# Graph attention in an eight-core kernel: raw turned x against centred weights, neighbour scores read back from DRAM, a setup of masks and weights alone

## The chip, the cores and the metric

The kernel runs on all eight cores of one Trainium2 chip. Every core executes the same program; they don't exchange data. The attention and Mamba stages are computed in full by each core, the later stages for 64 of the 512 nodes only. The metric is the device time in microseconds of the slowest core.

## What is computed

x holds 16 batches of 512 nodes with 128 features, adj a sparse 512x512 mask that includes the diagonal. Four residual blocks follow one another: graph attention, a Mamba-2 block, an Euler-integrated graph ODE and a mixture of experts. The change lies in the first:

```
h   = layernorm(x)                    # mean and variance over 128 features
Wh  = h @ W
s1, s2 = Wh @ a[:128], Wh @ a[128:]
e   = s1[:, :, None] + s2[:, None, :]
e   = where(e >= 0, e, 0.2 * e);  e = where(adj == 0, -inf, e)
x   = x + softmax(e, axis=-1) @ Wh
```

The Mamba block starts from the layernorm of the new x; its step widths dt are a product of that with four columns of `L0_ffn_W_in`.

## The kernel before

P = 128 partitions, B = 16 batches, T = 4 tiles of 128 nodes a batch. The stages run one after another, each in a block of its own with a barrier at its end: `setup` (0 to some 25 us), `attention` (to 212 us), `mamba`, `own_ode`, `experts`. Within a block each engine follows its own list of instructions, and semaphores order them across engines. The order of the work is that of these lists, written out by hand.

`setup`: SP issues the loads of adj, of the 64 columns `own`, of all 16 batches of x (`load_x`, 512 runs of 512 bytes each) and of four weights needed soon. POOL makes the masks. DVE scales adj to the Laplacian `L` and makes `NEGM` (-1e30 where there is no edge), and computes the layernorm statistics of batches 0 to 5. PE multiplies the own columns by L once (`own_power(1)`), and turns and multiplies small weights: `WEXT` is [W, W a1], `WA2B` holds W a2 in 128 equal columns, `WF` is the product of the two output weights.

`attention`: for batch b POOL's `norm(b)` makes the normalized h, PE's `transposes(b)` turns it, ACT's `keep_ht(b)` copies it to SBUF. PE's `project(b)` multiplies it by WA2B, which gives s2 of every node in all 128 partitions of the PSUM bank `gat_b_s2` (the trace calls it gat_b_s), and by WEXT, which gives Wh and s1; `keep_wh(b)` on DVE and ACT copies these to the ring `WH` of four. DVE's `mask(b)` adds s2 and NEGM and keeps the row maximum; `tops(b)` makes the exponent's bias. ACT's `leaky(b, t)` and `exp(b, t)` make the probabilities, PE's `turn(b, t)` turns them, `evacuate(b, t)` copies them to SBUF (t = 1 on DVE, the others on ACT), PE's `mix(b, t)` multiplies by Wh, and DVE's `update(b)` adds the result to x. Then comes the second layernorm: `stats`, `means` and `keep` on DVE, the reciprocal root on POOL, `norm2` on DVE, `transposes2` on PE, `keep_ht2` on ACT, `step_products` (dt) on PE and `keep_dt` on DVE. `own_rows` multiplies the own columns by L again, in six halves in iterations 4, 5, 7, 8, 10 and 11.

All of this is pipelined over a loop of 19 iterations. Iteration b holds turn, evacuate and mix of batch b, exp of b + 1, keep_wh, mask and leaky of b + 2, the transposes and projection of b + 3, the x statistics of b + 5 (`x_stats`, from batch 6), update of b - 1, norm2 and transposes2 of b - 2, the dt products of b - 3. In an iteration PE runs: turn 0, turn 1, step_products, own_rows, mix 0, turn 2, mix 1, transposes, turn 3, mix 2, project, transposes2, mix 3. DVE runs: evacuate, keep_dt, keep_wh, four masks, update, tops, x_stats, norm2, stats, means, keep. SP issues the weights of the later stages (`load_later`) at the start of the block.

A float32 product of 128 columns is two matmul instructions in the trace, a transpose is one.

## Time and profile before

| what | value |
|---|---|
| time, median of 3 runs | 702.73 us (702.27 to 745.86) |
| the profiled execution's time | 705.0 us |
| its span, slowest core (6) | 703.3 us |
| spans of all cores | 693.0 to 703.3 us |
| busy, PE / DVE / ACT / POOL | 617.8 / 543.8 / 460.9 / 408.2 us |
| mean granted TensorE clock, core 6 | 0.938 |

The span is from the first to the last instruction of a core. Busy times are sums over all stages. For a change in one stage its own timeline counts: which instruction waits, for what, and what is queued behind it. A number in square brackets behind a statement names the group of rows below that carries it.

### The profile page before, as it was taken

Reading aid. Unit: us, or ns where it says so; the run is one execution under the profiler, and the core shown is the slowest. Engines: PE = TensorE matmul, PEld = TensorE weight load, DVE = VectorE, ACT = ScalarE, POOL = GpSimd, SP = SyncE. Lnnn points to the kernel's source line nnn. Section 1 sums busy time; section 2 is a strip of 40 time slices with the busy share of each in tenths; the row PEclk is TensorE's granted clock in tenths of the full one; section 3 lists DMA queues with packets and bytes.
Section 4 is the critical chain, followed back from the end, with each engine's and each line's share of the span. In section 5 each row is a group of like instructions: output and inputs, shape, how many; then the busy total and the mean of one; then the engine's idle time right before and its main releaser. Section 6 shows DMA issues by size and latency. Waiting matters only on the chain. (4 is left out here: it accounts for less than half of the span.)

```text
span 703.3 us, 13818 instructions; the slowest of 8 cores (693.0 to 703.3 us)
## 1 busy us (share of the span) xinstructions
PE 617.8 (88%) x3959; PEld 530.4 (75%) x3959; DVE 543.8 (77%) x1561; ACT 460.9 (66%) x944; POOL 408.2 (58%) x574
## 2 busy tenths in 40 slices
PE   3579999999976989999999999999987979987884
PEld 3368998989864778888888888888874567875562
DVE  5338979777757678999999999999964667724896
ACT  1188887878827678888888888888842223405572
POOL 3622554451331378888888998888895452401452
PEclk9989999999976699999999999999995989998898
DMA  7720000000000000000000000000000000000001
GB/s 193 188 73 1 1 1 2 1 1 1 1 1 24 5 9 11 11 11 10 11 12 10 11 12 10 12 11 11 9 1 0 1 0 2 1 0 1 1 1 30
DMA packets 21290, 12.24 MB, mean 17 GB/s; under 512 B 5048, under 2 KB 19360, under 8 KB 21216
## 3 DMA queue, kind: packets, MB, share of 16 engines
q1 hardware_dynamic: 19584, 11.10, 6.3%
q8 instruction: 33, 0.54, 0.3%
q10 hardware_dynamic: 1632, 0.27, 0.2%
q14 instruction: 41, 0.34, 0.2%
HBM read 8.47 MB, written 0.79 MB: 13 GB/s over the span
## 5 line engine op out<-in xcount | busy, mean ns | idle before, releaser
L1235 DVE SCALAR_TENSOR_TENSOR mb_conv<-mb_b_proj,conv_w,mb_conv 128x511 f32<-128x511 f32 (+1 forms) x141 | 104.2, 743 | 7.2 <-ACT mb_conv L1028 4.6
L581 PE MATMUL gat_b_o<-gat_wh,gat_probs_t 128*128 128x128 f32 x512 | 72.1, 285 | 4.8 <-ACT gat_probs_t L669 4.3
L922 PEld LDWEIGHTS mb_b_y<-mb_xdt,mb_seg_exp 128*128 128x128 f32 x512 | 68.8, 195 | 3.6
L1187 POOL TENSOR_TENSOR mb_y_gated<-mb_y,mb_z 128x256 f32<-128x256 f32 x64 | 51.7, 808 | 33.7 <-DVE mb_y L1285 32.7
L581 PEld LDWEIGHTS gat_b_o<-gat_wh,gat_probs_t 128*128 128x128 f32 x512 | 65.4, 200 | 6.2 <-ACT gat_probs_t L669 6.1
L922 PE MATMUL mb_b_y<-mb_xdt,mb_seg_exp 128*128 128x64 f32 x512 | 65.4, 272 | 0.0
L1247 DVE TENSOR_TENSOR mb_seg_exp<-mb_seg_exp,mb_xh 128x512 f32<-128x512 f32 x64 | 56.2, 879 | 5.9 <-ACT mb_seg_exp L1061 5.9
L1168 POOL TENSOR_TENSOR mb_xdt<-mb_xh,dt 128x256 f32<-128x256 f32 x64 | 40.6, 634 | 24.6 <-ACT mb_xh L1073 17.3
L1061 ACT ACTIVATE mb_seg_exp<-mb_b_seg 128x512 f32<-128x512 f32 x64 | 38.3, 598 | 18.4 <-PE mb_b_seg L887 17.5
L1170 POOL TENSOR_TENSOR mb_xd<-mb_xh,d_wide 128x256 f32<-128x256 f32 x64 | 48.0, 751 | 0.0
L654 ACT ACTIVATE gat_leaky<-gat_masked,gat_wh 128x512 f32<-128x512 f32 x64 | 45.5, 716 | 2.1
L1750 ACT ACTIVATE ode_z_turned<-ode_b_z 128x512 f32<-128x512 f32 x16 | 9.6, 597 | 56.1 <-PE ode_b_z L91 56.1
L937 PE MATMUL mb_b_yt<-mamba_w_out_lin,mb_yt 128*128 128x128 f32 x256 | 43.9, 296 | 2.6 <-ACT mb_yt L1078 2.6
L663 ACT ACTIVATE gat_probs<-gat_leaky,gat_exp_bias 128x512 f32<-128x512 f32 x64 | 45.5, 714 | 0.0
L1169 POOL TENSOR_TENSOR mb_xw<-mb_xh,dt_decay_out 128x256 f32<-128x256 f32 x64 | 45.3, 708 | 0.0
L1835 POOL TENSOR_TENSOR ex_hw<-ex_r,router_wide 128x512 f32<-128x512 f32 x16 | 24.8, 1551 | 35.2 <-ACT ex_r L1947 21.2
L432 DVE CUSTOM_DVE_ANT_0 gat_masked<-gat_b_s,neg_mask 128x512 f32<-128x512 f32 x64 | 40.2, 684 | 5.2 <-PE gat_b_s L559 5.2
L1078 ACT ACTIVATE mb_yt<-mb_b_yt 128x256 f32<-128x256 f32 x64 | 24.1, 376 | 27.9 <-PE mb_b_yt L931 27.9
L390 POOL TENSOR_TENSOR rstd<-rstd,minus_half 128x4 f32<-128x4 f32 x10 | 10.5, 1046 | 53.1 <-DVE rstd L476 53.1
L405 POOL TENSOR_TENSOR X<-X,b_lin_wide 128x512 f32<-128x512 f32 x16 | 20.3, 1270 | 35.1 <-DVE mamba_h L502 33.9
L937 PEld LDWEIGHTS mb_b_yt<-mamba_w_out_lin,mb_yt 128*128 128x128 f32 x256 | 36.4, 200 | 5.3 <-ACT mb_yt L1078 4.1
L1194 POOL TENSOR_TENSOR mb_rms<-mb_rms,minus_half 128x1 f32<-128x1 f32 x64 | 38.1, 595 | 3.8 <-ACT mb_square L1087 3.6
(333 smaller groups left out, 1988.4 us busy)
## 6 DMA issues: line engine op xcount, KB each, us to landing
X<-in_x SPq DMA_DIRECT2D x16, 256.0 KB, 6.3
mb_ct<-mb_xbc SPq DMA_DIRECT2D x16, 128.0 KB, 2.2
seg_rows_in<-cum_rows SPq DMA_DIRECT2D x128, 2.0 KB
adj<-in_adj SPq DMA_DIRECT2D x4, 256.0 KB, 4.8
w<-in_L_ffn_W SPq DMA_DIRECT2D x2, 512.0 KB
seg_rows_in<-cum_rows SPq DMA_DIRECT2D x64, 4.0 KB
w<-in_L_ffn_Wo SPq DMA_DIRECT2D x1, 512.0 KB
out<-ex_out SPq DMA_DIRECT2D x2, 256.0 KB, 2.4
```

What stands on the lines that cost most here:

```text
L432: dve.tensor_tensor_reduce(ZM[u][:, t, :], b_s2[:, :], m.NEGM[:, t, :], 1.0, 3 * NEG, ALU.add, ALU.max, TOP[u][:, t:t + 1]).then_inc(S("ma ...
L581: mm = pe.matmul(b_o[u][:, t * P:(t + 1) * P], PT[t % 2][:, s, :], WH[b % RING][:, s, 0:128], start=(s == 0), stop=(s == T - 1))
L654: act.activation(V[:, t, :], ZM[u][:, t, :], ACT.Prelu, bias=WH[b % RING][:, t, 128:129], alpha=LEAK)\
L663: act.activation(PS[u][:, t, :], V[:, t, :], ACT.Exp, bias=BIAS[u][:, 1, t:t + 1], accum_out=SUM[b % RING][:, t:t + 1]).then_inc(S("exped" ...
L922: mm = pe.matmul(bank[:, HD * h:HD * h + HD], ES[q % 4][:, h, :], XDT[q % 2][:, HD * h:HD * h + HD], start=True, stop=True)
L937: mm = pe.matmul(b_yt[:, 256:384], YT[q % 2][:, g, :], m.WF[:, g, :], start=(g == 0), stop=(g == 1))
L1168: pool.tensor_tensor(heads(XDT[k][:, :]), xh, over_heads(m.DTS, q), ALU.mult).then_inc(S("x_scaled"), 1)
L1169: pool.tensor_tensor(heads(XW[k][:, :]), xh, over_heads(m.DD, q), ALU.mult).then_inc(S("x_scaled"), 1)
L1170: pool.tensor_tensor(heads(XD[q % 3][:, :]), xh, m.DH[:, :].unsqueeze(2).broadcast_to([P, HEADS, HD]), ALU.mult).then_inc(S("x_scaled"), 1)
L1187: pool.tensor_tensor(YG[q % 2][:, 0:INNER], Y[q % 2][:, :], ZS[b % 2][:, c, :], ALU.mult).then_inc(S("y_ready"), 1)
L1235: op = dve.scalar_tensor_tensor(out=dst, in0=bank_of(b, k)[:, 0:N - back], scalar=m.CW[:, g, 3 - back:4 - back], in1=dst, op0=ALU.mult, op ...
L1247: dve.tensor_tensor(es, es, XH[q % 3][:, 320:448].unsqueeze(1).broadcast_to([P, HEADS, P]), ALU.mult).then_inc(S("m_ready"), 1)
```

## The change

The layernorm in front of attention moves behind the projection. Since (x - mean) rstd W = rstd (x (W - column means of W)), PE multiplies raw x, loaded already turned (`in_x_turned`, 16 batches of 128x512, made on the host), with centred weights, and `keep_wh` scales the rows by rstd.

- Removed: `norm` on POOL, `transposes` on PE, `keep_ht` on ACT, the product with `WA2B`, and the extra copy of the statistics in `keep`.
- `WEXT` has 130 columns, [W, W a1, W a2] minus their column means. `keep_wh` is a multiply on DVE, and two activations on ACT in place of one.
- s2 is column 129 of `WH`. SP stores it to a DRAM row for each batch (512 elements of 4 bytes), waits for it to land, and loads it into all 128 partitions (256 KB) of one of two SBUF tiles `S2`, from which `mask` reads.
- x is loaded from a host layout with 2 KB a partition. Setup loads adj and a few batches; in attention SP loads x and turned x of batch b + 4 behind the scores of batch b, then up to three of the later weights.
- Setup keeps masks, W, a and alpha. The Laplacian, NEGM, the output weights and all x statistics are in attention. `own_rows` runs eight halves, in iterations 1, 2, 4, 5, 7, 8, 10 and 11, in a bank of its own, and no longer waits for `keep_dt`.
- On PE `project(b + 3)` stands behind turn 1, ahead of `step_products`; on DVE `keep_wh(b + 3)` stands behind `keep_dt`, ahead of the masks of b + 2.

```diff
+def load_x(sp, m, IN, b):
+    sp.dma_start(m.X[:, b * N:(b + 1) * N], IN["x_rows"][b]).then_inc(m.x_loaded[b // 2], 16)
+
+
+def load_xt(sp, m, IN, b):
+    sp.dma_start(m.XT[b % 4][:, :], IN["x_turned"][b]).then_inc(m.xt_loaded[b % 4], 16)
...
+                load_xt(sp, m, IN, 0)
+                load_x(sp, m, IN, 0)
+                load_x(sp, m, IN, 1)
+                load_xt(sp, m, IN, 1)
                 for t in range(T):
-                    sp.dma_start(ADJ[:, t, :], IN["adj"][t * P:(t + 1) * P, :]).then_inc(S(f"adj_loaded{t}"), 16)
...
+                    sp.dma_start(m.NEGM[:, t, :], IN["adj"][t * P:(t + 1) * P, :]).then_inc(m.adj_loaded, 16)
+                load_x(sp, m, IN, 2)
+                load_xt(sp, m, IN, 2)
+                load_x(sp, m, IN, 3)
...
+                dve.wait_ge(S("weights_loaded"), 16 * 2)
+                dve.tensor_copy(WRAW[:, 0:128], W0[:, :]).then_inc(S("w_raw"), 1)
+                dve.wait_ge(S("small_products"), 1)
+                dve.tensor_copy(WRAW[:, 128:130], b_small[:, 0:2]).then_inc(S("w_raw"), 1)
+                dve.wait_ge(S("w_sums"), 1)
+                dve.scalar_tensor_tensor(out=m.WEXT[:, :], in0=b_small[:, 256:386], scalar=-1.0 / P, in1=WRAW[:, :],
+                                         op0=ALU.mult, op1=ALU.add)
...
+                def s2_rows(b):
+                    sp.wait_ge(S("wh_ready0"), b + 1)
+                    sp.wait_ge(S("wh_ready1"), b + 1)
+                    sp.dma_start(m.s2[b].rearrange("(t p) -> p t", p=P), WH[b % RING][:, :, 129]).then_inc(S("s2_stored"), 16)
+                    sp.wait_ge(S("s2_stored"), 16 * (b + 1))
+                    wait(sp, S("masked"), (b - 1) * T)
+                    sp.dma_start(S2[b % 2][:, :], wide(m.s2[b], N)).then_inc(S(f"s2_loaded{b % 2}"), 16)
+
+                load_xt(sp, m, IN, 3)
+                sp.dma_start(m.RT[:, :, 0, :], IN["own"].rearrange("(t p) f -> p t f", p=P)).then_inc(S("own_loaded"), 16)
+                later = later_loads(m, IN)
+                n = 0
+                for b in range(B):
+                    s2_rows(b)
+                    if b == 0:
...
+                    if b + 4 < B:
+                        load_x(sp, m, IN, b + 4)
+                        load_xt(sp, m, IN, b + 4)
+                    while b and n < len(later) and n < 3 * b:
+                        dst, src = later[n]
+                        sp.dma_start(dst, src).then_inc(m.later_loaded, 16)
+                        n += 1
+                sp.wait_ge(m.later_loaded, 16 * len(later))
...
                 def keep_wh(b):
                     dve.wait_ge(S("wh_product"), b + 1)
+                    dve.wait_ge(S("x_rstd"), b + 1)
                     wait(dve, S("mixed"), (b - RING + 1) * T)
-                    dve.tensor_copy(WH[b % RING][:, 0:2, :], b_wh[0][:, 0:260].rearrange("p (t n) -> p t n", t=2)[:, :, 0:129])\
+                    dve.tensor_tensor(WH[b % RING][:, 0:2, :], b_wh[0][:, 0:260].rearrange("p (t n) -> p t n", t=2),
+                                      m.RSTD[:, b * T:b * T + 2].unsqueeze(2).broadcast_to([P, 2, 130]), ALU.mult)\
                        .then_inc(S("wh_ready0"), 1)
 
                 def mask(b, ts):
                     u = b % 2
-                    dve.wait_ge(S("s2_ready"), b + 1)
+                    dve.wait_ge(S(f"s2_loaded{u}"), 16 * (b // 2 + 1))
                     for t in ts:
                         wait(dve, S("leaky_made"), (b - 2) * T + t + 1)
-                        dve.tensor_tensor_reduce(ZM[u][:, t, :], b_s2[:, :], m.NEGM[:, t, :], 1.0, 3 * NEG, ALU.add,
+                        dve.tensor_tensor_reduce(ZM[u][:, t, :], S2[u][:, :], m.NEGM[:, t, :], 1.0, 3 * NEG, ALU.add,
                                                  ALU.max, TOP[u][:, t:t + 1]).then_inc(S("masked"), 1)
...
+                x_stats(0)
+                x_stats(1)
+                keep_wh(0)
+                for t in range(T):
+                    laplacian(t)
+                keep_wh(1)
+                no_edges()
+                for t in range(T):
+                    diagonal(t)
+                dve.wait_ge(S("mask_known"), 1)
+                mask(0, range(T))
+                tops(0)
+                x_stats(2)
+                keep_wh(2)
+                mask(1, range(T))
+                tops(1)
+                out_weights()
+                x_stats(3)
+                x_stats(4)
+                dve.wait_ge(S("soon_loaded"), 16 * 4)
                 dve.tensor_copy(DTB16[:, :].rearrange("p (t h) -> p t h", t=T),
-                                m.DTB[:, :].unsqueeze(1).broadcast_to([P, T, HEADS]))
-                for b in range(2):
-                    mask(b, range(T))
-                    keep_wh(b)
-                    tops(b)
+                                m.DTB[:, :].unsqueeze(1).broadcast_to([P, T, HEADS])).then_inc(S("dt_bias"), 1)
                 for b in range(B + 3):
                     if b < B:
                         evacuate(b, 1)
+                    if b == 3:
+                        dve.wait_ge(S("dt_bias"), 1)
                     if 3 <= b < B:
                         keep_dt(b - 3)
+                    if b + 3 < B:
+                        keep_wh(b + 3)
                     if b + 2 < B:
-                        keep_wh(b + 2)
                         mask(b + 2, range(T))
                     if 1 <= b <= B:
                         update(b - 1)
...
-                def transposes(b):
-                    wait(pe, S("ht_ready"), b)
-                    wait(pe, S("dt_raw"), b - 5)
-                    wait(pe, S("own_copied"), sum(k <= b - 3 for k in OWN_HALVES))
-                    for t in range(T):
-                        pe.wait_ge(S("h_ready"), b * T + t + 1)
-                        mm = pe.transpose(b_turn[:, t * P:(t + 1) * P], H[b % 2][:, t, :], m.IDENT[:, :])
-                    mm.then_inc(S("h_turned"), 1)
-
                 def project(b):
-                    u = b % 2
-                    pe.wait_ge(S("ht_ready"), b + 1)
-                    wait(pe, S("masked"), b * T)
-                    pe.matmul(b_s2[:, :], m.WA2B[:, :], HTS[u][:, :], start=True, stop=True).then_inc(S("s2_ready"), 1)
+                    pe.wait_ge(m.xt_loaded[b % 4], 16 * (b // 4 + 1))
                     wait(pe, S("wh_ready0"), b)
                     wait(pe, S("wh_ready1"), b)
                     for t in range(T):
                         at = 130 * (t % 2)
-                        mm = pe.matmul(b_wh[t // 2][:, at:at + 129], HTS[u][:, t * P:(t + 1) * P], m.WEXT[:, :],
+                        mm = pe.matmul(b_wh[t // 2][:, at:at + 130], m.XT[b % 4][:, t * P:(t + 1) * P], m.WEXT[:, :],
                                        start=True, stop=True)
                     mm.then_inc(S("wh_product"), 1)
...
+                project(0)
+                project(1)
+                pe.wait_ge(m.out_w_loaded, 16 * 3)
+                for g in range(2):
+                    mm = pe.transpose(b_own[:, 128 * g:128 * g + 128], m.WO[:, g, :], m.IDENT[:, :])
+                mm.then_inc(S("wo_turned"), 1)
+                project(2)
+                pe.wait_ge(S("wo_copied"), 1)
+                for g in range(2):
+                    mm = pe.matmul(b_own[:, 256 + 128 * g:384 + 128 * g], WOT[:, 128 * g:128 * g + 128], m.WL[:, :],
+                                   start=True, stop=True)
+                mm.then_inc(S("wf_product"), 1)
                 for b in range(B + 3):
                     if b < B:
                         turn(b, 0)
                         turn(b, 1)
+                    if b + 3 < B:
+                        project(b + 3)
                     if 3 <= b:
                         step_products(b - 3)
                     if b in OWN_HALVES:
-                        pe.wait_ge(S("dt_raw"), b - 2)
                         own_rows(OWN_HALVES[b])
                     if b < B:
                         mix(b, 0)
                         turn(b, 2)
                         mix(b, 1)
-                    if b + 3 < B:
-                        transposes(b + 3)
-                    if b < B:
                         turn(b, 3)
                         mix(b, 2)
-                    if b + 3 < B:
-                        project(b + 3)
                     if 2 <= b <= B + 1:
...
                 def keep_wh(b):
                     act.wait_ge(S("wh_product"), b + 1)
+                    act.wait_ge(S("x_rstd"), b + 1)
                     wait(act, S("mixed"), (b - RING + 1) * T)
-                    act.activation(WH[b % RING][:, 2:4, :], b_wh[1][:, 0:260].rearrange("p (t n) -> p t n", t=2)[:, :, 0:129], ACT.Copy)\
-                       .then_inc(S("wh_ready1"), 1)
+                    for t in (2, 3):
+                        q, at = b * T + t, 130 * (t - 2)
+                        mm = act.activation(WH[b % RING][:, t, :], b_wh[1][:, at:at + 130], ACT.Identity, scale=m.RSTD[:, q:q + 1])
+                    mm.then_inc(S("wh_ready1"), 1)
```

## Rows read from the trace of the kernel before

**Rows 1.** The page's first line: the slowest core's span, all cores' range.

```profile
span 703.3 us, 13818 instructions; the slowest of 8 cores (693.0 to 703.3 us)
```

**Rows 2.** A stretch: length, PE, PEld, DVE, ACT, POOL busy, clock, DMA, GB/s.

```profile
70.20:198.00 127.80, 124.06 (x1009) 116.34 (x1009) 103.43 (x469) 101.14 (x222) 55.65 (x80) 0.99 0.01 1
```

**Rows 3.** Timeline of PE: start us, duration us, line, output and inputs, count.

```profile
51.08 1.02 PE L559 MATMUL gat_b_s<-gat_ht,gat_wa_wide 128*128 128x512 f32 x2
51.94 1.05 PE L564 MATMUL gat_b_wh<-gat_w_ext,gat_ht 128*128 128x129 f32 x8
...
53.73 1.04 PE L572 MATMUL gat_b_pt<-ident,gat_probs 128*128 128x128 f32 x8
...
71.20 1.04 PE L572 MATMUL gat_b_pt<-ident,gat_probs 128*128 128x128 f32 x8
...
103.04 1.04 PE L572 MATMUL gat_b_pt<-ident,gat_probs 128*128 128x128 f32 x8
103.92 0.95 PE L599 MATMUL gat_b_turn<-mamba_in_w,mamba_HT 128*128 128x4 f32 x8
...
111.05 1.00 PE L593 MATMUL gat_b_turn<-ident,mamba_h 128*128 128x128 f32 x4
...
114.88 2.00 PE L609 MATMUL gat_b_turn<-own_rows_turned,L 128*128 128x64 f32 x16 [0.27 <-DVE dt_raw L507]
...
157.33 1.04 PE L572 MATMUL gat_b_pt<-ident,gat_probs 128*128 128x128 f32 x8
...
177.53 1.04 PE L572 MATMUL gat_b_pt<-ident,gat_probs 128*128 128x128 f32 x8
```

**Rows 4.** Timeline of DVE, iteration 6 and the start of 7.

```profile
104.12 0.69 DVE L452 COPY gat_probs_t<-gat_b_pt 128x512 f32<-128x512 f32 x1 [1.85 <-PE gat_b_pt L572]
...
104.91 0.17 DVE L507 TENSOR_TENSOR dt_raw<-gat_b_turn,dt_bias_wide 128x16 f32<-128x16 f32 x1
...
109.29 0.86 DVE L470 BATCH_NORM_STATS2 gat_x_stats<-X 128x6 f32<-128x128 f32 x4
...
110.56 1.11 DVE L502 TENSOR_SCALAR mamba_h<-X,mean_var,rstd 128x128 f32<-128x128 f32 x4
...
112.90 0.34 DVE L96 TENSOR_SCALAR mean_var<-gat_mean_var 128x8 f32<-128x8 f32 x1
...
113.86 0.69 DVE L452 COPY gat_probs_t<-gat_b_pt 128x512 f32<-128x512 f32 x1 [0.54 <-PE gat_b_pt L572]
```

**Rows 5.** Timeline of all engines, from setup to the first mix.

```profile
14.58 10.79 SPq L188 DMA_DIRECT2D X<-in_x  x10
...
18.24 0.42 PE L274 MATMUL setup_turn<-ident,gat_w 128*128 128x128 f32 x1
...
21.70 0.60 DVE L326 TENSOR_SCALAR mamba_w_out_lin<-setup_small,mamba_norm_w 128x128 f32<-128x128 f32 x2
...
26.17 5.19 POOL L398 TENSOR_SCALAR gat_h<-X,minus_mean,rstd 128x128 f32<-128x128 f32 x12 [3.85 <-POOLq L110]
...
44.25 2.08 PE L581 MATMUL gat_b_o<-gat_wh,gat_probs_t 128*128 128x128 f32 x8 [3.43 <-ACT gat_probs_t L669]
```

**Rows 6.** DMA issues, 0 to 240 us: count, KB each, us to landing.

```profile
X<-in_x SPq DMA_DIRECT2D x16, 256.0 KB, 6.3
...
cum_rows<-mb_seg_exp SPq DMA_DIRECT2D x4, 64.0 KB, 1.6
...
alpha<-in_L_gnn_alpha_train ACTq DMA_DIRECT2D x1, 2.0 KB, 4.2
gat_a<-in_L_gnn_a ACTq DMA_DIRECT2D x1, 1.0 KB, 6.0
```

**Rows 7.** Groups of instructions: line, count, busy us, mean ns, idle before.

```profile
L1247 DVE TENSOR_TENSOR mb_seg_exp<-mb_seg_exp,mb_xh 128x512 f32<-128x512 f32 x64 | 56.2, 879 | 5.9 <-ACT mb_seg_exp L1061 5.9
...
L654 ACT ACTIVATE gat_leaky<-gat_masked,gat_wh 128x512 f32<-128x512 f32 x64 | 45.5, 716 | 2.1
...
L432 DVE CUSTOM_DVE_ANT_0 gat_masked<-gat_b_s,neg_mask 128x512 f32<-128x512 f32 x64 | 40.2, 684 | 5.2 <-PE gat_b_s L559 5.2
```

257 lines of the change are left out of this document (97 added, 160 removed).

## The prediction

> **What bounds the kernel now.** I read the span line first, then the busy time by stretch, and then the timelines of PE and DVE over single attention iterations. The slowest core takes 703.3 us and the fastest 693.0 [rows 1]. The change touches only setup and attention, the first 212 us, so I let everything behind stand. From 70.2 to 198 us PE is busy 124.06 of 127.80 us [rows 2]. The reader should distrust this: modelled PE ends overlap stalls, and iterations differ.
>
> Attention iteration b begins where `turn(b, 0)` starts. The PE timeline shows iteration 1 at 53.73, 3 at 71.20, 11 at 157.33, 13 at 177.53 [rows 3]. The DVE timeline shows `evacuate` starting at 104.12 in iteration 6 and at 113.86 in iteration 7, a period of 9.74 us, with 0.54 us of DVE idle before the second, but 1.85 us before the first, which follows an iteration with `own_rows` [rows 4]. So iterations without `own_rows` are not limited by PE's work. Their ring is: DVE `evacuate` at 104.12, through masks, update, x statistics, to `norm2` at 110.56 (6.44 us); PE's `transposes2`, waiting for it, at 111.05 (+0.49); then those transposes, mix 3 and two turns until the next evacuation at 113.86 (+2.81) [rows 3, 4]. PE work removed elsewhere does not shorten this ring.
>
> **The loop, part by part.** From PE go, each batch, one 128x512 product (`gat_b_s`, 51.08 to 51.94: 0.86 us) and four transposes (the eight of two turns start at 103.04 and end with the next group at 103.92, so four take 0.44): 1.30 us [rows 3]. POOL loses `norm`, ACT `keep_ht`; neither is in the ring. ACT gains one pass of `keep_wh`, likewise covered: busy 101.14 of 127.80 us [rows 2], it has about 2 us of slack an iteration. DVE loses the 128x8 copy (112.90, 0.35 with its gap) behind `norm2` [rows 4]; that only lengthens DVE's idle time. `keep_wh` on DVE becomes a multiply of the same 260 elements; I charge nothing, as it stays one pass from PSUM.
>
> Added to the ring is a wait. In iteration 6 the step products start at 103.92, directly behind two turns, and `keep_dt` starts at 104.91, just behind both them and the evacuation [rows 3, 4]. After the change PE puts `project(b + 3)` before `step_products(b - 3)`, while DVE still takes `keep_dt(b - 3)` before `keep_wh` and all four masks. The four projections cost the same as a mix: from 51.94 to 53.73 there are one of each, so 0.89 [rows 3]. `keep_dt` starts 0.89 late; behind it queue masks, update and `norm2`, and PE waits for that. Ring: 9.74 + 0.89 = 10.63 us. Bounds: 9.4 if masks from SBUF save some 0.06 each and the wait is partly absorbed, 10.9 if the multiply is slower by a quarter microsecond.
>
> `own_rows` costs PE 2.00 us (114.88) [rows 3], some 1.9 without overlap. PE before `transposes2` then does two turns 0.88, project 0.89, step 1.0, own 1.9, three mixes 2.7 and two turns 0.88: 8.25 us, less than the 8.90 at which the ring lets `transposes2` start (8.01 now, 103.04 to 111.05, plus 0.89). So `own_rows` is free there. Two more halves of it enter the loop (iterations 1 and 2).
>
> Sum for the loop: iterations 3 to 10 take 157.33 - 71.20 = 86.13 now and 8 x 10.63 = 85.0 afterwards: -1.1. Iterations 11 and 12 take 20.20 now; without x statistics (109.29 to 110.56) the ring is 1.27 shorter [rows 4], 9.36, and the one with `own_rows` 9.5: 18.9, -1.3. Iterations 1 and 2 take 17.47; the second stays on its ring, the first gains own rows on PE (0.88 + 0.89 + 1.9 + 4.5 = 8.2 against 8.0): +0.3. Iterations 13 to 18 have no projection and keep their times: 0. Loop: **-2.1 us**.
>
> **The start.** Setup now ends late because SP issues all sixteen `X` loads in it; the last group is issued from 14.58 for 10.79 us, to 25.37, and attention's first work is at 26.17 [rows 5]. DVE's last setup instruction, from 21.70, ends at 22.3. After the change SP has eleven 128-row loads, each 256 KB, and the block ends with the weights. `gat_a` now lands 6.0 us after issue [rows 6]; issued second, at 1.3, it is there at 7.3. Its chain of transpose, copy, product, copy, column sums and centring is like that from 18.24 to 22.3, which also has the output weights: I take 3 us, and 0.8 for the alpha chain behind it. Attention can start at about 12 (bounds 10 and 15).
>
> It can't mix at once. Two x statistics, rstd and `keep_wh(0)` bring the s2 column at about 15. The store is 512 elements of 4 bytes; nearest rows are `alpha`, the same shape inbound under load, 4.2 us, and `cum_rows` stores, whole rows without load, 1.6 [rows 6]. I take 4.2 in the start, with loads of 3.4 MB ahead of it. The read-back is 256 KB, between 1.6 and `X`'s 6.3 [rows 6]: I take 2.5. With issues, the first mask is at 22.5. Then SP must issue four soon loads and two x loads before the second store: its mask comes at about 28.5. Before iteration 0 can mix, ACT runs four leaky and three exp passes (0.716 each, 5.0 together [rows 7]; with the first mask's 0.6, the sums' read-out, some 0.5, and an evacuation of 0.6, 6.7 us). Mixing begins at 35.2 against 44.25 [rows 5]. DVE meanwhile does masks, `out_weights`, two x statistics, the last of which needs `x` 5, issued behind the second read-back: about 35.5, level with ACT. Iteration 0 after that has no transposes and has its projection done: about 7.8 us to `turn(1, 0)` where there are 9.5 now, at 43.0 against 53.73. Start: **-10.7 us** (bounds -6 and -14: the two round trips by 1.6 + 1.6 or by 6.3 + 6.3, of which ACT's and DVE's other work covers a part).
>
> **The masks' operand.** They read the scores from PSUM and the mask from SBUF now, at 684 ns; both lie in SBUF afterwards. A 128x512 `TENSOR_TENSOR` with two SBUF inputs takes 879 ns on average in a later stage [rows 7]. I take 684, hence 0: POOL is busy 55.65 of 127.80 us in this stage with `norm` [rows 2], which it loses, and what is left for it waits for the x statistics and `norm2`, later in the iteration than the masks. The other end is 4 x 0.195 = 0.78 us in each of the ten rings of iterations 3 to 12, +7.8. The rule that speaks against the change is of the Trainium skill, "SBUF — State Buffer", section SBUF: two separate sides: a VectorE operation with two SBUF inputs and a GpSimd operation that reads SBUF shut each other out, one waiting for the other's whole instruction. By that rule the sum would be the 7.8 higher if the two met, and as the row of the later stage is an average over such meetings, the trace does not contradict it.
>
> **In the loop the round trip is covered.** `keep_wh(b + 3)` ends some 3.6 us into an iteration of 10.63; its mask comes at 3.2 in the next: 10.2 us for both issues (0.9) and both landings. 4.2 + 2.5 + 0.9 = 7.6. Even with `X`'s 6.3 it is 11.4, 1.2 late. SP between has two x loads and three later ones, some 2.5 us. If the cover is gone, each microsecond is paid in about 13 iterations.
>
> **Sum:** 703.3 - 10.7 - 2.1 = 690.5 of span. The median of the runs, 702.73, is 0.6 below this span (the profiled execution itself took 705.0): **690.0 us**.
>
> **Rivals.**
> - *Work, not the ring.* If keep_dt's wait is absorbed and buffers let engines run ahead, an iteration costs the larger of PE's work (7.75, with own rows 9.65) and DVE's (9.2 - 0.35 = 8.85): iterations 3 to 10 take 5 x 9.65 + 3 x 8.85 = 74.8, 10 us less: **680**. For it speaks PE's 97% busy; against it that in iteration 6 DVE idles 0.54 us for PE and PE waits for `norm2` in the same turn, which work alone doesn't explain.
> - *A poor start.* The first store waits behind all the loads, attention mixes near 41: **696 to 698**.
> - *Masks stretch.* VectorE and POOL meet at the masks after all, at the 879 ns of [rows 7]: the +7.8 above, **698**. This is also what the rule of "SBUF — State Buffer" in the Trainium skill would do.
> - *Round trip late in every iteration* (the other side). SP waits for landing before each read-back, with x loads and later loads ahead. Place: mask(b + 3). It turns the result slower once it passes 10.2 + 26.8/13 = 12.3 us; if both take `X`'s 6.3 it is 13.5, 3.3 late, 13 x 3.3 = +43: **733**. Against it: from 70 us on the DMA engines carry 1 GB/s now [rows 2], and x adds two loads an iteration only.
> - *Clock.* Ten microseconds separate the cores now [rows 1], though all do the same work. It can move any case by some 5; this is in the ranges, not a case.
>
> **Chances.** Forecast 0.50 (own range 684 to 697), work-bound 0.20, poor start 0.16, masks 0.06, late round trip 0.08. 2% is 14 us, about what measurement tells from no change: the line is 688.7. Faster takes the second and nearly two fifths of the first: 0.39. Slower: 0.08. Same: 0.53. Range 680 to 703: it leaves out the late round trip and the ends of the others.
>
> **What would show it.** Right: mixing starts near 35; iterations 3 to 10 all near 10.6 whatever own rows do; DVE idle about 0.9 before `dt_raw`, released by PE; masks at 0.68; no wait on S2 loads in the loop. Wrong: DVE waits for the s2 rows past iteration 1; iterations with own rows longer than others (PE binds); attention's start past 15; masks at 0.88.

## The result and the profile after

The changed kernel takes 887.03 us (median of four runs, 882.07 to 890.66) against 703.38 for the kernel before beside it: ratio 1.2613, interval 1.2529 to 1.2697. The forecast was 690, range 680 to 703. Some executions of any of these kernels come out slow at a lower clock (the 745.86 before is one); ratios and intervals leave them out. The slowest core of the profiled execution is core 6, 886.9 us.

The page's first lines and two of its costliest groups (busy us, mean ns, idle before them, what ended it) answer to [rows 1] and [rows 7]:

```profile
span 886.9 us, 13540 instructions; the slowest of 8 cores (874.5 to 886.9 us)
...
PE 628.8 (71%) x3865; PEld 545.0 (61%) x3865; DVE 544.1 (61%) x1551; ACT 458.9 (52%) x944; POOL 377.9 (43%) x497
...
L369 DVE CUSTOM_DVE_ANT_0 gat_masked<-gat_s_rows,neg_mask 128x512 f32<-128x512 f32 x64 | 40.5, 689 | 178.9 <-DMA gat_s_rows<-s_rows 178.9
L624 ACT ACTIVATE gat_leaky<-gat_masked,gat_wh 128x512 f32<-128x512 f32 x64 | 45.6, 716 | 179.9 <-DVE gat_top L369 177.7
```

A mask costs 689 ns, as before. What is new is the idle time ahead of the masks, 178.9 us, which the read-back of the s2 row ends. The added time is 184 us. ACT's leaky passes then wait for the masks, nearly as long.

The timeline of after (start, duration, then what it waited for) shows the start of attention, then two iterations of SP's queue:

```profile
10.65 0.87 DVE L407 BATCH_NORM_STATS2 gat_x_stats<-X 128x6 f32<-128x128 f32 x4 [0.63 <-PEq L110]
...
13.24 0.43 DVE L360 TENSOR_TENSOR gat_wh<-gat_b_wh,rstd 128x260 f32<-128x260 f32 x1
...
13.95 0.38 SPq L304 DMA_DIRECT2D s_rows<-gat_wh  x1
...
29.46 0.34 SPq L307 DMA_DIRECT2D gat_s_rows<-s_rows  x1
...
34.52 0.38 SPq L304 DMA_DIRECT2D s_rows<-gat_wh  x1
37.73 0.69 DVE L369 CUSTOM_DVE_ANT_0 gat_masked<-gat_s_rows,neg_mask 128x512 f32<-128x512 f32 x1 [19.01 <-DMA gat_s_rows<-s_rows]
...
68.11 2.08 PE L546 MATMUL gat_b_o<-gat_wh,gat_probs_t 128*128 128x128 f32 x8 [1.55 <-ACT gat_probs_t L639]
...
194.64 0.39 SPq L304 DMA_DIRECT2D s_rows<-gat_wh  x1
...
209.62 1.13 PE L529 MATMUL gat_b_wh<-gat_w_ext,x_turned 128*128 128x130 f32 x8
...
215.33 0.35 SPq L307 DMA_DIRECT2D gat_s_rows<-s_rows  x1
215.73 0.42 SPq L158 DMA_DIRECT2D X<-in_x_rows  x1
216.20 0.42 SPq L162 DMA_DIRECT2D x_turned<-in_x_turned  x1
...
217.67 0.25 SPq L324 DMA_DIRECT2D seg_rows_in<-in_seg_left  x1
218.01 0.39 SPq L304 DMA_DIRECT2D s_rows<-gat_wh  x1
225.12 0.69 DVE L369 CUSTOM_DVE_ANT_0 gat_masked<-gat_s_rows,neg_mask 128x512 f32<-128x512 f32 x1 [13.02 <-DMA gat_s_rows<-s_rows]
```

Attention starts at 10.65 us and copies its first projected tile at 13.24, both a little before the forecast 12 and 15. But the first store, issued at 13.95, is followed by its read-back only at 29.46: SP waits for it to land, and that takes 15.5 us for 2 KB. In the loop it is 20.7 (194.64 to 215.33); over the sixteen stores 10.6 to 22.3, median 17.7. The next projected tile has its products by about 210.8 (209.62 + 1.13), and SP comes to its store at 218.01, some 7 us later. So SP's queue is itself a ring: landing, read-back issue, x and weight loads, next store. From the third store (57.51) to the twelfth (260.41) it takes 22.5 us a batch, against 10.63 forecast for the loop: 18.45 from a store's issue to the read-back's and 4.09 from there to the next store, on average. SP's waits bear this out: 243 us in all for stores to land, 7.3 for projected tiles (12 to 380 us). The read-back's landing (9.8 us from 215.33 to the mask at 225.12) is not even in that ring; it is what a mask waits for on top.

Two windows of after (columns as [rows 2]) and three DMA rows (count, KB, median us to landing, 0 to 420 us):

```profile
10.00:400.00 390.00, 190.19 (x1222) 179.18 (x1222) 146.06 (x653) 135.28 (x300) 53.74 (x50) 0.69 0.27 38
...
347.00:353.00 6.00, 4.44 (x19) 4.01 (x20) 5.52 (x26) 4.69 (x10) 1.53 (x2) 0.50 0.00 0
```

```profile
x_turned<-in_x_turned SPq DMA_DIRECT2D x16, 256.0 KB, 10.9
X<-in_x_rows SPq DMA_DIRECT2D x16, 256.0 KB, 9.8
gat_s_rows<-s_rows SPq DMA_DIRECT2D x16, 256.0 KB, 9.4
```

From 347 to 353 us the last store is in flight (issued 333.09, read back at 353.53), and the DMA engines' busy share is 0.00: this is latency, not bandwidth. The window is a short one; before it, from 339 to 346, the engines move the read-back of the batch before. The run below that reads distinct rows shows the same over a whole store: in flight from 295.67 to 313.19, busy share 0.02 from 296 to 313.

Over the stage PE is granted 0.69 of its clock, against 0.99 in the loop before [rows 2]; it is busy for 190 of 390 us. PE idles from 335.3 to 348.16, the granted clock falls near 340, and in the 6 us shown it is 0.50, the lower of its two levels (1.2 GHz): the mix at 348.16 takes 2.08 us, the one at 333.76, at the full clock, 1.06. How much of the 184 us this is was not separated.

### The profile page after: what moved, and what is told of

The parts are those of the page before. It is cut to its first block and busy times, and to the rows that moved or that the text cites. A ratio compares the mean times of both kernels' runs of the same rounds, so it can differ in the third digit from the quotient of the medians.

```text
span 886.9 us, 13540 instructions; the slowest of 8 cores (874.5 to 886.9 us)
## 1 busy us (share of the span) xinstructions
PE 628.8 (71%) x3865; PEld 545.0 (61%) x3865; DVE 544.1 (61%) x1551; ACT 458.9 (52%) x944; POOL 377.9 (43%) x497
## 5 line engine op out<-in xcount | busy, mean ns | idle before, releaser
L546 PE MATMUL gat_b_o<-gat_wh,gat_probs_t 128*128 128x128 f32 x512 | 93.1, 341 | 128.9 <-ACT gat_probs_t L639 128.9
L546 PEld LDWEIGHTS gat_b_o<-gat_wh,gat_probs_t 128*128 128x128 f32 x512 | 84.7, 250 | 132.6 <-ACT gat_probs_t L639 132.6
L369 DVE CUSTOM_DVE_ANT_0 gat_masked<-gat_s_rows,neg_mask 128x512 f32<-128x512 f32 x64 | 40.5, 689 | 178.9 <-DMA gat_s_rows<-s_rows 178.9
L334 POOL TENSOR_TENSOR rstd<-rstd,minus_half 128x4 f32<-128x4 f32 x16 | 16.6, 1038 | 271.2 <-DVE rstd L413 271.2
L1209 DVE SCALAR_TENSOR_TENSOR mb_conv<-mb_b_proj,conv_w,mb_conv 128x511 f32<-128x511 f32 (+1 forms) x141 | 104.3, 744 | 7.2 <-ACT mb_conv L1002 4.6
L537 PE MATMUL gat_b_pt<-ident,gat_probs 128*128 128x128 f32 x256 | 44.4, 316 | 43.3 <-ACT gat_probs L633 43.3
L537 PEld LDWEIGHTS gat_b_pt<-ident,gat_probs 128*128 128x128 f32 x256 | 37.4, 169 | 43.9 <-ACT gat_probs L633 43.9
```

What stands on the lines that cost most here:

```text
L369: dve.tensor_tensor_reduce(ZM[u][:, t, :], S2[u][:, :], m.NEGM[:, t, :], 1.0, 3 * NEG, ALU.add, ALU.max, TOP[u][:, t:t + 1]).then_inc(S("m ...
L537: mm = pe.transpose(b_pt[t % 2][:, s * P:(s + 1) * P], PS[b % 2][:, t, s * P:(s + 1) * P], m.IDENT[:, :])
L546: mm = pe.matmul(b_o[u][:, t * P:(t + 1) * P], PT[t % 2][:, s, :], WH[b % RING][:, s, 0:128], start=(s == 0), stop=(s == T - 1))
L1209: op = dve.scalar_tensor_tensor(out=dst, in0=bank_of(b, k)[:, 0:N - back], scalar=m.CW[:, g, 3 - back:4 - back], in1=dst, op0=ALU.mult, op ...
```

## The experiments

The kernel before, beside the runs, had a median of 702.82, 704.38, 703.25, 705.57 and 704.29 us in the five groups in which they ran.

### What the DMA pair costs, and which half of it

**Without store and read-back.** These three SP lines and a wait between them go; the masks read a tile of zeros.

```diff
-                    sp.dma_start(m.s2[b].rearrange("(t p) -> p t", p=P), WH[b % RING][:, :, 129])...
-                    sp.wait_ge(S("s2_stored"), 16 * (b + 1))
-                    sp.dma_start(S2[b % 2][:, :], wide(m.s2[b], N))...
```

> Leaves the neighbour scores out of the computation: no store, no read-back, the masks add a tile of zeros that DVE writes once; everything else is the changed kernel. Theory 'round trip' (all of the loss is the two DMAs of each batch being late): the rest of the change behaves as the prediction's other terms say, about 690 us, iterations 3 to 10 at 10.6 us, first mix near 30 (it has no round trip in the start either). Rival 'something else is also slow' (x loads of 8 MB, the new order): stays above 720.

**Distinct rows read back**, the store unchanged:

```diff
-                    sp.dma_start(S2[b % 2][:, :], wide(m.s2[b], N))...
+                    sp.dma_start(S2[b % 2][:, :], IN["x_rows"][b])...
```

> Changes the computation: the read-back takes 128 different DRAM rows of 2 KB (the batch of x) in place of one row of scores 128 times; the store stays, and the load still waits for it. Rival 'shared row' (128 reads of one row of 2 KB are what makes the load take 9.4 us): landing falls to some 3 us. Rival 'bytes' (256 KB beside the x loads): landing stays near 9. Time: the store's ring on SP (16.5 us to landing, 0.35, 3.1 of other issues: 20) stays, so 870 to 885 us by both if SP's ring sets the pace; about 840 if the chain through two iterations does.

**Spread store** on top of that: 512 bytes between the elements.

```diff
-                m.s2 = nc.dram_tensor("s2_rows", (B, N), F32, kind="Internal").ap()
+                m.s2 = nc.dram_tensor("s2_rows", (B, N, 128), F32, kind="Internal").ap()
```

> As the run with 128 different rows read back, and in addition the store's 512 elements of 4 bytes go to DRAM addresses 512 bytes apart, each in a run of its own, where they lay within 2 KB. Theory 'element by element' (the price is of 512 writes of 4 bytes, wherever they go): the store's landing stays at 15 to 17 us and the time within 10 us of the run before. Rival 'crowded row' (many engines write into the same 2 KB): the landing falls below 5 us, the time to 700 to 740 us.

**Compact store**: POOL copies column 129 into a 128x4 tile, stored as 128 runs of 16 bytes in the same 2 KB; the read-back of the one row stays (neighbours permuted).

> Changes the computation: POOL first copies the score column of a batch into a 128x4 tile, and SP stores that as 128 runs of 16 bytes next to each other in the same 2 KB, so that the scores come back in another order of nodes; the read-back of one row 128 times stays. Theory 'element by element': a quarter of the descriptors, landing near 5 us, period some 12 to 15 us an iteration, 780 us or less. Rival 'crowded row': landing stays at 12 us or more, the time above 840 us.

Measured: 691.53 us (ratio 0.9823, 0.9771 to 0.9875), 837.23, 694.0 and 707.84; the last three, like every run of the next section but the half store (two), are of one execution each. So store and read-back cost 887.0 - 691.5 = 195.5 us. Reading distinct rows in place of the shared one gives back 49.8; spreading the store's elements gives back another 143.2.

The 49.8 do not come from the shorter read-back itself (4.4 us against 9.4, median), which is not in SP's ring. In that run the ring is 18.7 us a batch (55.93 to 223.87 over nine): the stores, unchanged, land 15.17 us after issue on average in this stretch, where they took 18.45, and 3.49 pass before the next store, where it was 4.09. Some 13 batches at 3.9 us less are the 50. Why the stores land sooner beside distinct reads is open; my 870 to 885 for this run assumed that they would not.

With the same 512 elements of 4 bytes, spread out, SP's timeline is:

```profile
76.10 0.39 SPq L304 DMA_DIRECT2D s_rows<-gat_wh  x1
77.94 0.35 SPq L307 DMA_DIRECT2D gat_s_rows<-in_x_rows  x1
```

1.8 us in place of 14 to 15 with distinct read-backs (74.71 to 88.66, 91.45 to 106.55). With room between them, 512 small elements cost little; where they lie matters. The compact version then refutes the crowded row as I had put it (landing at 12 us or more, above 840 us): with 128 runs of 16 bytes in the same 2 KB the store lands in 2.7 (median, 1.4 to 9.5). So neither rival held: not the number of writes wherever they go, and not the row of 2 KB as such. The compact version is slower than the spread one still; its read-back lands in 6.5 (median), and masks wait for it five times, 19.0 us in all.

### What in the crowded row costs

> As the run that stored its 512 four-byte elements 512 bytes apart and read back distinct rows (its output is not the reference's), but 64 bytes apart (the row of 2 KB becomes 32 KB). The store took 15 to 16.5 us with 4 bytes between elements and 1.8 with 512. If what collides is a small piece of memory of up to 64 bytes (a line), the store takes 1.8 to 2.5 us and the kernel about 694; if pieces of about 512 bytes collide, 8 elements share one, and the store takes 4 us or more; if it is a piece of 2 KB or more, 8 us or more. In the last case the loop waits again, above 720 us.

> As the run with the spread store (1.8 us, kernel 694), but the read-back takes one constant row of 2 KB for all 128 partitions, as the change's read-back does, in place of 128 distinct rows (output not the reference's). If reading one row 128 times is itself dear, landing is 6 to 9 us against 2.8 and the masks wait little or not at all, as the store is quick: 694 to 705 us. If the 9.4 us median of the changed kernel came from sharing the row with the stores' writes, it is 2.8 to 3.5 here.

> As the run that read back distinct rows with the store unchanged (837 us, stores landing 14.0 to 15.1 us after issue), but the store writes only the first 256 of the 512 elements, 4 bytes apart as before (output not the reference's). If the writes into the crowded row are served one after the other at some 27 to 30 ns each, landing is 7 to 8.5 us (256 x 0.027 to 0.030 plus 1.6 fixed is 8.5 to 9.3 at most) and the kernel far below 837, near 700 to 730. If the time belongs to the row and not to the count (one long hold for each store), it stays at 14 us and the kernel near 837.

The edits are the tensor's last dimension (16 in place of 128), `wide(IN["x_rows"][b, 0], N)` as the source of the read-back beside the spread store, and `[:, 0:2]` on both sides of the store. Measured: 697.04, 693.85 and 818.8 us (the traced one of the half store's two; the other took 826.36).

A constant 2 KB row read into all partitions lands in 4.0 us (median), 2.8 for distinct rows, so the read alone is not the 9.4 of the changed kernel. Beside the 4-byte store distinct rows landed in 4.4, so a part goes with the company of the stores. Whether the rest is the reading of a row just written is open.

The half store spoke against what I held by then, that writes to the row are served one by one at some 30 ns. With 256 elements SP's timeline still shows:

```profile
157.17 0.39 SPq L304 DMA_DIRECT2D s_rows<-gat_wh  x1
171.89 0.35 SPq L307 DMA_DIRECT2D gat_s_rows<-in_x_rows  x1
```

14.7 us. Half of the elements, nearly the same time, but also half of the memory. That holds for the first twelve stores, beside x loads. The last x loads are issued just ahead of the thirteenth store, and from it on the half store lands in 8.2 to 9.7 us, about what the 30 ns would give; the whole store's last four took 10.3 to 17.5. So the count is not ruled out as a part of the time. Next I varied how many share a piece of memory, with last dimensions 4 and 2:

> As the run with elements 64 bytes apart (store 2.2 us in the loop), but 16 bytes apart, so four elements share 64 bytes (output not the reference's). Halving the number of elements with 4 bytes between them left the store at 14.6 to 17.7 us while loads ran, so its time does not go by the count of writes. New theory: writes into the same 64 bytes are served one after the other, about 1 us each (16 of them: 16 us; half the store has half the pieces with 16 each, so the same time). Then 4 per piece take about 4 us, between 3 and 5. Rival, the time belongs to a store that is dense as a whole (anything in a few KB): 8 us or more.

> As before, 8 bytes apart: eight elements share 64 bytes (output not the reference's). The theory of pieces of 64 bytes served write by write: about 8 us, between 6.5 and 9; then the trip of store and read-back (8 plus 3 to 4, issues 0.9) is 12 to 13 us against a cover of 10.2, and the loop waits some 2 us in many iterations: 705 to 735 us. A threshold between 16 and 4 bytes: 2 to 4 us and 694 us, or 15 us and 830.

Measured: 698.46 and 714.32 us. The store's DMA row of the kernels with elements 64, 16 and 8 bytes apart (median to landing last):

```profile
s_rows<-gat_wh SPq DMA_DIRECT2D x16, 2.0 KB, 2.2
```

```profile
s_rows<-gat_wh SPq DMA_DIRECT2D x16, 2.0 KB, 3.0
```

```profile
s_rows<-gat_wh SPq DMA_DIRECT2D x16, 2.0 KB, 6.4
```

| bytes between elements | elements in 64 bytes | landing, us | kernel, us |
|---|---|---|---|
| 512 | 1 | 2.2 | 694.0 |
| 64 | 1 | 2.2 | 697.0 |
| 16 | 4 | 3.0 | 698.5 |
| 8 | 8 | 6.4 | 714.3 |
| 4, half of them | 16 | 14.6 to 18.8, the last four 8.2 to 9.7 | 818.8 |
| 4 | 16 | mostly 14.0 to 19.5 | 837.2 |

From 64 bytes upwards the distance does nothing; below it the time rises with the number of writes that share 64 bytes. The compact store fits in, though it has only 128 writes in all: sixteen elements in 64 bytes, but four writes, and 2.7 us against 3.0 for four writes 16 bytes apart. The time is less than 1 us a write at four and eight, and about 1 at sixteen, so "served one by one, 1 us each" is the shape and not an exact law. 3.0 is at the lower edge of my 3 to 5, 6.4 just below my band of 6.5 to 9. Two things stay open. The piece need not be 64 bytes: no run has 32 between elements. And apart from the half store, closer elements also mean a smaller target in all, 8, 4 and 2 KB. The Trainium skill, "DMA: Bandwidth & Descriptors", Specifications, has the DMA engines read, modify and write for transfers below 512 bytes. By size alone all six rows would cost alike; the 2.2 against 6.4 and 15 shows that the distance between the writes decides. That read-modify-writes of one piece queue for each other would fit, but no run here shows the inside of it.

### The loop without the trip: is the ring real?

**Step products first.** From the version without the DMAs, on PE:

```diff
-                    if b + 3 < B:
-                        project(b + 3)
                     if 3 <= b:
                         step_products(b - 3)
+                    if b + 3 < B:
+                        project(b + 3)
```

> Leaves out the store and the read-back of the s2 row (its masks add zeros, so the output is not the reference's), as the run without both DMAs did (691.5 us, iterations of 10.67 us), and does one thing more: TensorE takes the step products of batch b-3 before the projections of batch b+3, not behind them. Ring theory of the prediction: the period of 10.63 contains 0.89 us in which keep_dt waits on VectorE for dt products that stand behind the projections. Taking them first takes this out: iterations of about 9.8 us (TensorE is busy for 9.90 of 10.67 us at full clock in the window 81.65:92.32, so its work becomes the bound between 9.9 and 10.0 where there are own rows), and some 9 to 12 iterations times 0.7 to 0.9 us give 681 to 685 us. Rival, work bound: the period is already the work of TensorE plus what its order leaves open, and stays at 10.6; time 690 to 692 us.

**And gat_wh later.** On DVE `keep_wh(b + 3)` behind `update(b - 1)`, not ahead of the masks:

> As the run without both DMAs and with the step products first (691.7 to 694.9 us, its masks add zeros), and VectorE takes its half of the projected tile of batch b+3 behind update(b-1), not ahead of the masks. With the step products first, VectorE no longer idled before dt_raw (10.0 us in all before) but 0.82 us before gat_wh, waiting for the projections: the period stayed 10.66. Ring theory, mended: VectorE needs nothing that stands behind the second product before its masks; with gat_wh behind the update, the 0.8 us leaves the ring: period 9.8 to 9.9 us (9.84, or TensorE's own 9.9 of work with own rows) against 10.66 at full clock, and with 8 to 10 such iterations 684 to 687 us. Rival (work bound, TensorE 9.9 us busy of 10.67 leaves only what its own gaps are): period 10.5 or more, 690 to 694 us.

DVE's timeline in the version without the DMAs, with the step products first, and with gat_wh late too:

```profile
81.65 0.69 DVE L385 COPY gat_probs_t<-gat_b_pt 128x512 f32<-128x512 f32 x1 [0.79 <-PE gat_b_pt L535]
83.33 0.17 DVE L440 TENSOR_TENSOR dt_raw<-gat_b_turn,dt_bias_wide 128x16 f32<-128x16 f32 x1 [0.99 <-PE gat_b_turn L564]
...
92.32 0.69 DVE L385 COPY gat_probs_t<-gat_b_pt 128x512 f32<-128x512 f32 x1 [0.79 <-PE gat_b_pt L535]
```

```profile
83.19 0.69 DVE L385 COPY gat_probs_t<-gat_b_pt 128x512 f32<-128x512 f32 x1 [0.79 <-PE gat_b_pt L535]
83.98 0.17 DVE L440 TENSOR_TENSOR dt_raw<-gat_b_turn,dt_bias_wide 128x16 f32<-128x16 f32 x1
84.98 0.43 DVE L356 TENSOR_TENSOR gat_wh<-gat_b_wh,rstd 128x260 f32<-128x260 f32 x1 [0.82 <-PE gat_b_wh L527]
...
93.85 0.69 DVE L385 COPY gat_probs_t<-gat_b_pt 128x512 f32<-128x512 f32 x1 [0.79 <-PE gat_b_pt L535]
```

```profile
88.50 0.69 DVE L385 COPY gat_probs_t<-gat_b_pt 128x512 f32<-128x512 f32 x1 [0.79 <-PE gat_b_pt L535]
89.28 0.18 DVE L440 TENSOR_TENSOR dt_raw<-gat_b_turn,dt_bias_wide 128x16 f32<-128x16 f32 x1
93.11 0.42 DVE L356 TENSOR_TENSOR gat_wh<-gat_b_wh,rstd 128x260 f32<-128x260 f32 x1
98.28 0.69 DVE L385 COPY gat_probs_t<-gat_b_pt 128x512 f32<-128x512 f32 x1 [0.79 <-PE gat_b_pt L535]
```

The first has the forecast loop where the clock is full: period 10.67 (92.32 - 81.65), 0.99 of idle time before dt_raw, released by PE. Reordering PE alone missed: 694.39 us (0.9853, 0.9821 to 0.9884) where I wrote 681 to 685. The wait before dt_raw is gone, but 0.82 stands before gat_wh, and the period is 10.66. DVE needed both products before its masks, so their order doesn't matter. With gat_wh behind the update neither is waited for: period 9.78, with own rows and without, 684.59 us (0.9724, 0.9673 to 0.9775). The ring, not PE's work, sets the pace.

The clock is the other part of these times. Iterations 3 to 10 of the version without the DMAs take 90.4 us on the profiled core and not 8 x 10.67 = 85.4: iterations 3, 6, 7, 9 and 10 take 12.42, 12.01, 10.99, 11.58 and 11.42, at a granted clock of 0.86 to 0.98, while the other three have 1.00 and 10.67. In iteration 6 PE waits 2.56 us for `norm2` (until 100.18), and from 102.0 to 104.3 it is granted 0.50. With the step products first, iteration 10 takes 14.90 (clock 0.62). So a ring is read from iterations at the full clock, and the kernel's time holds both.

### The row without DRAM

POOL multiplies the identity by column 129, and one matmul of ones with that 128x512 tile puts the row on all partitions, in the PSUM bank that `own_rows` had; `own_rows` returns to the second half of the turning bank.

```diff
+                    pool.tensor_tensor(DG[b % 2][:, :, :], m.IDENT[:, :].unsqueeze(1).broadcast_to([P, T, P]),
+                                       WH[b % RING][:, :, 129:130].broadcast_to([P, T, P]), ALU.mult)...
...
+                    pe.matmul(b_s2[:, :], m.ONES[:, :], DG[b % 2][:, :, :].rearrange("p t q -> p (t q)"), ...)
...
-                        dve.tensor_tensor_reduce(ZM[u][:, t, :], S2[u][:, :], m.NEGM[:, t, :], ...)
+                        dve.tensor_tensor_reduce(ZM[u][:, t, :], b_s2[:, :], m.NEGM[:, t, :], ...)
```

> Computes everything, with no trip through DRAM: GpSimd multiplies the identity by column 129 of the projected tile (128 x 512 with broadcasts, one instruction per batch, estimate 1.3 to 1.6 us from the bias add of the same shape at 1.27 us), one matmul of ones with these 512 columns puts the row of scores on all partitions in one PSUM bank (0.4 to 0.9 us of TensorE per batch), and the masks read that bank directly. Own rows go back to the second half of the turning bank. Theory of the crowded DRAM row: nothing of the 184 us is left, and the time is that of the run without the DMAs (691.5) plus the dearer masks: 16 x 4 masks at 879 ns (the row of the nearest operation with one operand in PSUM) in place of 689, 0.76 us in each iteration of the ring, 8 to 13 iterations, so 698 to 702 us; if the masks from PSUM cost the same, 692 to 694 us. Rival (the 184 us came from the other parts of the change, the order or the earlier start, and only partly from the DRAM row): 720 us or more.

> As the version that makes the row with a diagonal tile and one matmul, with the step products ahead of the projections. By the ring theory 6 to 9 us less than that version: 690 to 695 us; by the work bound theory the same time as that version within 1 us.

> As the version with the diagonal tile and the step products first, but ScalarE copies the row from PSUM into SBUF once a batch (estimate 0.58 us, as its evacuations of 128 x 512) and the four masks read it there at 689 ns. If the masks' price is on the ring, this gives back 0.76 us in each iteration and costs ScalarE 0.58 us of its slack (busy 8.3 of 10.67 us in the window of the run without the DMAs): 683 to 688 us, the fastest of the versions that compute everything. If ScalarE becomes the bound (8.3 to 9.3 plus 0.58 against 9.8): within 2 us of the version without the copy.

> Computes everything: the version with the diagonal tile and one matmul, step products first, gat_wh behind the update, and the matmul of the row behind the fourth mix. By the mended ring theory TensorE's work is the bound where there are own rows (9.9 plus 0.86 for the row: 10.8) and the ring 9.8 elsewhere: 687 to 692 us against 692.5 for the diagonal version alone. If the row's matmul now comes late for the masks (projected tile, GpSimd 1.05, matmul 0.86, then the masks), VectorE waits for it in each iteration and it is slower, 695 to 705 us.

> Computes everything: diagonal tile, step products first, and on VectorE masks, update, tops, gat_wh of batch b+3, x statistics; the row's matmul stays behind the third mix, where TensorE waits for norm2 anyway. The version before this one had a period of 11.51 us: 9.79 of the mended ring, 0.86 for the row's matmul behind the fourth mix and 0.88 because a 128x4 operation of VectorE (0.16 alone) met GpSimd's diagonal product and took 1.04. Ring theory with the port: both are gone, period 9.8 without own rows and, as TensorE then has 9.9 + 0.86 of work less its pauses, up to 10.3 with them; 684 to 688 us, faster than both kernels of the case. Rival: the diagonal product (1.05 us on GpSimd) meets the x statistics or norm2 instead, each of which then takes up to 1 us more: period 10.7, 691 to 694 us.

| version | us | ratio, interval |
|---|---|---|
| diagonal tile | 692.49 | 0.9834, 0.9807 to 0.9860 |
| and step products first | 695.53 | 0.9893, 0.9843 to 0.9944 |
| and the row copied to SBUF by ACT | 700.95 | 0.9953, 0.9936 to 0.9969 |
| step products first, gat_wh behind the update, row's matmul behind the fourth mix | 700.9 | 0.9962, 0.9939 to 0.9985 |
| step products first, gat_wh behind `tops`, row's matmul behind the third mix | 681.77 | 0.9664, 0.9624 to 0.9703 |

Of these only the last differs from the kernel before by more than 2%. The first settles the main question: the change's other parts are sound, and nothing but the way through DRAM made it slow. Masks from PSUM took 685 ns, so my surcharge from the 879 ns row was wrong there. The second was to gain 6 to 9 us and gained none: its period is 10.67 as well, as DVE waits for gat_wh instead. The third missed too (683 to 688 expected), and the fourth is not at its 687 to 692 but in the 695 to 705 that I gave a late row.

The copy to SBUF was meant to save time and cost some. The timeline of DVE and POOL in that version, and below it in the version that reads PSUM:

```profile
87.82 1.05 POOL L345 TENSOR_TENSOR gat_s_diag<-ident,gat_wh 128x512 f32<-128x512 f32 x1 [2.38 <-DVE gat_wh L373]
87.88 1.54 DVE L382 CUSTOM_DVE_ANT_0 gat_masked<-gat_s_rows,neg_mask 128x512 f32<-128x512 f32 x1
```

```profile
94.02 1.05 POOL L344 TENSOR_TENSOR gat_s_diag<-ident,gat_wh 128x512 f32<-128x512 f32 x1 [2.01 <-DVE gat_wh L372]
94.46 0.69 DVE L381 CUSTOM_DVE_ANT_0 gat_masked<-gat_b_s,neg_mask 128x512 f32<-128x512 f32 x1
```

A mask with both inputs in SBUF that starts just behind POOL's product takes 1.54 us; with one input in PSUM, under the same product, 0.69. The 0.86 lengthens the ring: its period is 11.52 (85.14 to 96.66) against 10.67. This agrees with the rule of the Trainium skill, "SBUF — State Buffer", section SBUF: two separate sides, that the prediction weighed. The changed kernel escaped it because POOL had nothing to do while its masks ran: none of the 64 overlaps an instruction of POOL's.

The fourth version has the same meeting elsewhere, and the row's matmul (0.86) in the ring:

```profile
90.11 0.15 DVE L392 SCALAR_TENSOR_TENSOR gat_exp_bias<-gat_top,gat_wh 128x4 f32<-128x4 f32 x1
...
90.28 1.05 POOL L344 TENSOR_TENSOR gat_s_diag<-ident,gat_wh 128x512 f32<-128x512 f32 x1 [5.66 <-DVE gat_wh L372]
90.30 1.04 DVE L395 SCALAR_TENSOR_TENSOR gat_exp_bias<-gat_exp_bias 128x4 f32<-128x4 f32 x1
```

An operation of 0.16 us takes 1.04. 9.78 + 0.86 + 0.88 = 11.52; measured 11.51. Moving gat_wh behind `tops`, so that POOL's product runs under the one-input x statistics, and the matmul to where PE waits for `norm2` anyway, takes nearly all of both away. DVE's timeline in the last version:

```profile
110.03 0.69 DVE L401 COPY gat_probs_t<-gat_b_pt 128x512 f32<-128x512 f32 x1 [1.16 <-PE gat_b_pt L549]
...
120.22 0.69 DVE L401 COPY gat_probs_t<-gat_b_pt 128x512 f32<-128x512 f32 x1 [1.16 <-PE gat_b_pt L549]
...
130.10 0.69 DVE L401 COPY gat_probs_t<-gat_b_pt 128x512 f32<-128x512 f32 x1 [0.86 <-PE gat_b_pt L549]
```

Periods of 10.19 with own rows and 9.88 without, and 681.77 us: faster than both kernels of the case, 3.4% below the one before, and below my 684 to 688. The shorter ring is only a part of it. Against the plain diagonal version's 10.67 it gives some 4.7 us over iterations 3 to 10 (80.7 us in place of 8 x 10.67); on the profiled core that version took 90.4 for them. From 60 to 150 us all eight cores of the last version are granted 1.00 of the clock, where those of the diagonal version have 0.92 to 0.96. Why the clock stays up here no run tests, so the faster clock is measured and not explained, and my forecasts by the ring alone left it out.

## Why the prediction was wrong

- **The step that failed** is the store's term, 4.2 us, in "In the loop the round trip is covered" and in the start. I took it from the `alpha` row [rows 6] as "the same shape inbound". It is the same shape but a load: sixteen elements share 64 bytes as the source there, as the target here. As a target they cost 17.7 us (median; 10.6 to 22.3). The range's other end, `X`'s 6.3, was no bound for this, since no row of before has a store of that kind; the `cum_rows` stores write whole rows. Nor did the idle DMA engines (1 GB/s [rows 2]) speak for a quick landing: the busy share is 0.02 while the last store of the distinct-row run is in flight.
- **The read-back**, 2.5, was mis-sized as well: 9.4. With 17.7 and 9.4 the trip takes 28.0 us with its issues, against a cover of 10.2.
- **What was left out** is that SP, by waiting for the landing, becomes a ring of its own. The price of each late microsecond was put on the cover of one mask; the runs show 22.5 us a batch on SP's queue. The rival "round trip late in every iteration" had the mechanism and the sign, and a chance of 0.08. It was priced at 733 because it used the same rows. Its rule, 13 iterations times the excess over 10.2, gives 231 us with the measured landings, where the pair cost 195.5.
- **The start.** Attention's start at 12 held within its bounds (10.65). First mask at 22.5: 37.73. First mix at 35.2: 68.11, through two landings of 15.5 and 16.5. Without the DMAs it is at 32.79; with the spread store and distinct rows, whose trip is nearest to the one I priced, at 36.01.
- **The loop's ring** held in size and place at the full clock, once the DMAs were gone: 10.67 against 10.63, also with own rows (81.65 to 92.32 and 115.32 to 125.99), 0.99 before dt_raw against 0.9. The reason given was half right: not project's place ahead of the step products, but that DVE needs both before its masks. And iterations 3 to 10 took 90.4 us against 85.0, as the granted clock fell in five of them; the prediction had the clock in its range only, at some 5 us.
- **Masks from SBUF** at +0 held, for the reason given: 689 ns, with POOL idle.
- **Rivals.** Work-bound (680) did not come; 9.78 with gat_wh late is what a shorter ring gives. With the store and read-back taken out, the kernel ran at 691.5 against my 690.0, but this closeness is partly luck: it mixes earlier than forecast, as it has no trip in its start, and its loop loses 5.4 us to the clock. The fairer test is the spread store with distinct rows, 694.0: its start is within a microsecond of the forecast, and iterations 3 to 10 take 90.1.

## What to carry to other kernels

Before you send a column through DRAM, count how many separate writes each 64 bytes of the target receive, and take the store's price from a store row of that pattern; if none is in the trace, the term is open upwards and its ring, not just its cover, must be priced. A queue that waits for its own landing and then issues everything else has a period of landing plus issues, whatever lies over it. To turn a column into a row on all partitions, a diagonal product and one matmul (1.05 us on POOL, 0.86 on PE) kept the whole exchange on the core.

## What the runs showed of the hardware

- 512 writes of 4 bytes from 128 partitions land in 2.2 us (median) when they are 64 or 512 bytes apart, 3.0 at 16, 6.4 at 8 and 15.4 at 4 bytes, with distinct rows read back between them. The DMA engines' busy share was 0.02 in the flight of a store at 4 bytes. The same 2 KB as 128 writes of 16 bytes land in 2.7.
- A two-input VectorE operation in SBUF that starts behind a GpSimd product of 1.05 us takes up to 0.88 longer, whatever its own length (0.16 to 1.04, 0.68 to 1.54); a 128x512 mask with one operand in PSUM takes nothing extra (0.69).
- TensorE's granted clock fell to 0.86 to 0.98 in five of iterations 3 to 10 of the version without the DMAs, and these took 0.3 to 1.8 us longer than the others; in the last version it stayed at 1.00 on all eight cores (60 to 150 us). The cause is not tested.
